# Ranks by bf16 counts, a last block sent from two buffers, and the experts' first steps made beside the last sends, in an eight-layer kernel

## The diff under test

It has four parts. (1) In `rank` the triangle, the ones and the marks of the chosen experts become bf16 (all are zeros and ones); the product that adds the base stays fp32 and is issued first, before the marks are there. (2) In the attention the last block's second copy is sent from a buffer of its own (`twin`), so nothing waits for the first copy to land; one small GpSimd operation (`space`) stands between the two, and one is put before the last four sends of `phase_between` as well. (3) Shares (`shift`, `exps`, `weigh`, `gap_exps`, `share`) move from the experts' first tiles to the end of the phase before, and ScalarE there runs one Silu on a spare column. (4) The first three weight copies and the first four row addresses are made there too.

```diff
 def rank(self, pe, b, out):
-    pe.wait_ge(e["chosen"].sem, e["chosen"].at(b))
     if b:
         pe.wait_ge(e["places"].sem, e["places"].at(b - 1))
-    pe.matmul(out, k.w["const"]["upinc"], self.both..., start=True, stop=False, ...)
+    else:
+        pe.wait_ge(e["chosen"].sem, e["chosen"].at(0))
+    pe.matmul(out..., k.w["const"]["ident"], row4(self.base, 5), start=True, stop=False, ...)
+    pe.wait_ge(e["chosen"].sem, e["chosen"].at(b))
+    pe.matmul(out, self.upto, self.both..., start=False, stop=False, ...)      # upto, ones, both: bf16
     for t in range(4):
-        pe.matmul(out[:, 8 * t + 8:40]..., self.ones, row4(self.both[:, t, :], 4 - t), ...)
-    pe.matmul(out..., k.w["const"]["ident"], row4(self.base, 5), start=False, stop=True, ...).then_inc(ranked)
+        ins = pe.matmul(out[:, 8 * t + 8:40]..., self.ones, row4(self.both[:, t, :], 4 - t), stop=(t == 3), ...)
+    ins.then_inc(e["ranked"].sem, 1)

+def name_last(self, dve):                       # VectorE, in the attention's last steps
+    dve.tensor_copy(self.names[:, last], self.no[:, 0, last])
+    dve.tensor_copy(self.twin_names, self.no[:, 1, last])
+def make_twin(self, act):
+    act.activation(self.twin[:, :, 0:P], self.kept[:, self.tl(NBLK - 1), 0:P], ACT.Copy).then_inc(second_named)
+def send_last(self, pool):
+    pool.wait_ge(e["places"].sem, e["places"].at(b))
+    self.send(pool, b, 0)
+    self.space(pool)
+    pool.wait_ge(o["second_named"].sem, o["second_named"].at(0))
+    for j in range(4):
+        pool.indirect_dma_start(self.rows, ...self.place[:, 1, t:t + 1]..., self.twin[:, j, :], None)...
+def space(self, pool):
+    pool.tensor_tensor(two[2][:, 0, :], two[1][:, 0, :], self.k.neghalf[:, 0:4], ALU.pow)

 # attention, GpSimd
-            for n, blk in ((1, NBLK - 2), (0, NBLK - 1), (1, NBLK - 1)):
-                sort.name(pool, blk, n)
-                sort.send(pool, blk, n)
+            sort.name(pool, NBLK - 2, 1)
+            sort.send(pool, NBLK - 2, 1)
+            sort.send_last(pool)
 # attention, ScalarE and VectorE, after the last logits
+            sort.make_twin(act); sort.exps(act); sort.first_weights(act)
...
+            sort.shift(dve)
             sort.tables(dve, k.scr)
+            sort.weigh(dve); sort.share(dve)

+    def first_rows(sp):                         # SyncE, at the end of the phase before
+        sp.wait_ge(tables_made)
+        for j in range(4):
+            firsts.append(sp.value_load(d.table[0:1, 1, j:j + 1], ...))
+    def first_weights(act):
+        act.wait_ge(arrive, 16 * pieces)
+        act.wait_ge(tables_made)
+        for j in range(3):
+            keep_weights(act, j)
+        d.gap_exps(act)
+        act.activation(k.neghalf[:, 63:64], k.neghalf[:, 60:61], ACT.Silu)

 # phase_sorted_experts: SyncE, ScalarE, VectorE
-            row = sp.value_load(d.table[0:1, 1, j:j + 1], ...)
+            row = firsts[j] if j < 4 else sp.value_load(d.table[0:1, 1, j:j + 1], ...)
-            if j == 2: d.exps(act)
-            if j == 5: d.gap_exps(act)
-            if there(j + 3): keep_weights(j + 3)
+            if 3 <= j + 3 < SORTED: keep_weights(act, j + 3)
-        d.shift(dve)
-            if j == 4: d.weigh(dve)
-            if j == 8: d.share(dve)

 # phase_between: VectorE, ScalarE, GpSimd
+        d.shift(dve)
         d.tables(dve, k.scr[:, 3400:])
+        d.weigh(dve); d.share(dve)
+        d.exps(act); d.first_weights(act)
             if 0 <= b - 2 < NBLK:
+                if b == NBLK + 1:
+                    d.space(pool)
                 pool.wait_ge(d.e["second_named"].sem, d.e["second_named"].at(b - 2))
                 d.send(pool, b - 2, 1)
```

More of the change, by code:

```diff
@@ L457, in phase_linear_attention @@
         (512,), (512,), (512,), (512,), (2, 512), (4, 128), (4, 129), (2, 144), (4, 16), (4, 128), (512,), base=k.scr2)
-    ones_set = k.sem("ones_set")
+    ones_set = k.signals(1, constants_set=1)["constants_set"]
     heads16 = cst["bd8"].rearrange("p (h d) -> p h d", d=8)[:, :, 0]
@@ L475, in pool @@
     def pool(pool):
-        pool.memset(vb[:, :, 128:129], 1.0).then_inc(ones_set, 1)
+        pool.memset(vb[:, :, 128:129], 1.0).then_inc(ones_set.sem, 1)
         pool.wait_ge(k.arrive["l0"], 16)
@@ L489, in pe @@
         pe.wait_ge(k.arrive["l0"], 16)
-        pe.wait_ge(ones_set, 1)
+        pe.wait_ge(ones_set.sem, ones_set.at(0))
         def sums(b):
@@ L1230, in sp @@
             heads_out(sp, c)
+        if sort:
+            sort.first_rows(sp)
     def pool(pool):
@@ L1459, in pe @@
                 pe.wait_ge(e["proj_read"].sem, e["proj_read"].at(b - 1))
+                pe.wait_ge(ln.e["logits_read"].sem, ln.e["logits_read"].at(b - 2))
                 sort.rank(pe, routed(b), count)
@@ L1467, in pe @@
         if sort:
+            pe.wait_ge(ln.e["logits_read"].sem, ln.e["logits_read"].at(BATCH - 1))
             sort.rank(pe, NBLK - 1, count)
@@ L1542, in act @@
         keep_logits(BATCH - 1)
+        if sort:
+            sort.make_twin(act)
+            sort.exps(act)
+            sort.first_weights(act)
     def dve(dve):
@@ L1576, in dve @@
                 sort.prepare(dve)
+            if sort and (b, s) == (BATCH, 1):
+                sort.name_last(dve)
             if has(nat_of(b, s)[0]):
@@ L1597, in dve @@
             sort.places(dve, NBLK - 1, count)
+            sort.shift(dve)
             sort.tables(dve, k.scr)
+            sort.weigh(dve)
+            sort.share(dve)
     front(Opening(project, high, low, heads_out))
@@ L1629, in phase_delta_inputs @@
         (512,), (512,), (2, 512), (2, 512), (1024,), (16,), (16,), (2, 2), (2,))
-    means_set, bias_turned = k.sem("means_set"), k.sem("gate_bias_turned")
+    means_set, bias_turned = k.signals(1, constants_set=1)["constants_set"], k.sem("gate_bias_turned")
     def cols(it):
@@ L1653, in pe @@
         ins.then_inc(bias_turned, 1)
-        pe.wait_ge(means_set, 1)
+        pe.wait_ge(means_set.sem, means_set.at(0))
         def project(it):
@@ L1713, in gate @@
                            bias=bias[:, n:n + 1]).then_inc(e["gate_kept"].sem, 1)
-        act.wait_ge(means_set, 1)
+        act.wait_ge(means_set.sem, means_set.at(0))
         for it in range(-1, NBLK):
@@ L1747, in dve @@
         dve.tensor_copy(bias, ps[:, 7, 0:2 * P].rearrange("p (n c) -> p n c", c=P)[:, :, 0])
-        dve.drain().then_inc(means_set, 1)
+        dve.drain().then_inc(means_set.sem, 1)
         dve.wait_ge(k.arrive["l2a"], 16)
@@ L2328, in phase_mix_inputs @@
     c, sg, zg, u, share, wr, br, hl = k.carve((2, 512), (512,), (2, 512), (2, 512), (32, 5), (5,), (5,), (3, 32))
-    router_set = k.sem("router_set")
+    router_set = k.signals(1, constants_set=1)["constants_set"]
     wo = attention_buffers(k)[3]
@@ L2346, in pe @@
     def pe(pe):
-        pe.wait_ge(router_set, 1)
+        pe.wait_ge(router_set.sem, router_set.at(0))
         def project(it):
@@ L2438, in dve @@
         dve.tensor_tensor(wo, wo, w["ls1"], ALU.mult)
-        dve.drain().then_inc(router_set, 1)
+        dve.drain().then_inc(router_set.sem, 1)
         def conv(it):
@@ L2492, with __init__ @@
 class Dispatch:
-    def __init__(self, k, rows, weights, soft, factor=None):
+    def __init__(self, k, rows, weights, soft, desk, factor=None):
         self.k, self.rows, self.weights, self.soft, self.factor = k, rows, weights, soft, factor
         self.e = k.signals(NBLK, chosen=1, ranked=1, places=1, **(dict(named=1, second_named=1) if soft else {}))
-        self.once = k.signals(1, shifted=1, prob_exp=1, **(dict(gap_ready=1, gap_exp=1) if soft else {}))
+        self.once = k.signals(1, shifted=1, prob_exp=1, tables_made=1,
+                              **(dict(gap_ready=1, gap_exp=1) if soft else dict(second_named=1)))
         self.sent = [k.signals(NBLK // 2, **{"scatter_%d" % n: 64})["scatter_%d" % n] for n in range(4)]
@@ L2505, in __init__ @@
         self.names = self.kept.bitcast(I32)[:, :, P:P + 1].rearrange("p t a -> p (t a)")
-        self.ones = k.combine.rearrange("p t c -> p (t c)")[:, 0:P]
+        halves = k.combine.rearrange("p t c -> p (t c)")[:, 0:P].bitcast(BF16)
+        self.ones, self.upto = halves[:, 0:P], halves[:, P:2 * P]
         self.place = k.small.bitcast(I32)[:, 64:128].rearrange("p (n t) -> p n t", t=TILES)
@@ L2513, in __init__ @@
         self.no, self.at8 = name.bitcast(I32), at8.bitcast(mybir.dt.uint32)
-        self.down, self.gap, self.r = k.carve((TILES, 8), (TILES,), (TILES,), base=self.room)
+        self.both = self.both.rearrange("p t n -> p (t n)").bitcast(BF16)[:, 0:40].rearrange("p (t n) -> p t n", n=8)
+        self.down, self.gap, self.r, self.twin = k.carve((TILES, 8), (TILES,), (TILES,), (4, P + 1), base=desk)
+        self.twin_names = self.twin.bitcast(I32)[:, :, P:P + 1].rearrange("p t a -> p (t a)")
         self.top8 = k.logits[:, :, 8:16]
@@ L2528, in prepare @@
         dve.memset(self.ones, 1.0)
+        dve.tensor_copy(self.upto, self.k.w["const"]["upinc"])
```

(64 more changed lines are left out.)

## The computation

```python
def moe(x, Wg, W1, W2, W3):                       # seventh layer
    probs = softmax(flat @ Wg)
    topp, topi = top_k(probs, 2)
    topp = topp / (sum(topp) + 1e-08)
    for e in range(8):
        h = silu(flat @ W1[e]) * (flat @ W3[e])
        out = out + cw[:, e:e + 1] * (h @ W2[e])  # cw: topp at the two chosen experts

def ffn(x, router, gate, up, down):               # eighth layer
    probs = softmax(x @ router)
    weights, indices = top_k(probs, 2)
    norm_weights = softmax(weights)               # a second exponential
    # silu(x @ gate[e]) * (x @ up[e]) @ down[e], summed with norm_weights
```

## Baseline

| | us |
|---|---|
| median of three runs | 1954.23 (1953.79 to 1958.02) |
| the profiled execution, its own time | 1938.5 |
| its span in the profile | 1936.6 |
| TensorE busy in the span | 1553.0 (80%) |
| VectorE busy | 1149.6 (59%) |
| ScalarE busy | 848.9 (44%) |
| GpSimd busy | 566.5 (29%) |
| rows sent for the seventh layer | from 1301.6 to 1534.2 of the span |
| rows sent for the eighth layer | from 1682.2 to 1777.4 of the span |

### Its profile

One profiled execution on the slowest core, in us unless ns is written; L12 is line 12 of the kernel. 1 busy time (PEld: TensorE's weight loads), 2 busy tenths in 40 slices (PEclk: granted clock), 3 DMA queues, 4 the chain that ended last, 5 costly groups with the idle time before them and its releaser, 6 DMA issues. The chain is left out here.

```text
span 1936.6 us, 47083 instructions
## 1 busy us (share of the span) xinstructions
PE 1553.0 (80%) x16783; PEld 1151.5 (59%) x16783; DVE 1149.6 (59%) x3230; ACT 848.9 (44%) x1634; POOL 566.5 (29%) x782
## 2 busy tenths in 40 slices
PE   5789899999788888789997867888988399342992
PEld 3645566666455655578886645455555299342992
DVE  5746577777466656536553558688886264462443
ACT  2422355655411114434442326466666288000883
POOL 4111011111111112433211221113333356375564
PEclk9989799999899998799997979699999599555996
DMA  4000222222089400000001000222321143221234
GB/s 180 1 2 4 70 59 57 56 56 57 1 261 325 154 1 1 1 3 4 3 3 50 19 1 5 71 65 78 82 75 48 35 128 112 70 78 43 84 91 147
DMA packets 84686, 125.01 MB, mean 65 GB/s; under 512 B 17328, under 2 KB 70576, under 8 KB 82928
## 3 DMA queue, kind: packets, MB, share of 16 engines
q1 hardware_dynamic: 75824, 104.30, 18.5%
q0 software_dynamic: 8640, 17.78, 2.6%
HBM read 67.47 MB, written 55.59 MB: 64 GB/s over the span
## 5 line engine op out<-in xcount | busy, mean ns | idle before, releaser
L1551 DVE TENSOR_REDUCE small<-ps 128x8 f32<-128x1024 f32 (+1 forms) x256 | 311.9, 1223 | 104.4 <-PE ps L1337 70.4
L1478 ACT ACTIVATE scr<-ps 128x1024 f32<-128x1024 f32 x256 | 262.0, 1023 | 207.5 <-PE ps L1312 120.8
L244 POOL TENSOR_TENSOR rstd<-vare,neghalf 128x4 f32<-128x4 f32 (+1 forms) x72 | 63.2, 878 | 410.2 <-DVE vare L223 409.6
L2852 POOL DMA_INDIRECT results<-scr x142 | 136.0, 957 | 109.2 <-DVE scr L2839 54.2
L1350 PE MATMUL ps<-scr 128*32 128x256 f32 x2048 | 166.5, 398 | 0.2 <-ACT scr L1478 0.2
L1299 PEld LDWEIGHTS ps<-scr_r 32*128 32x128 f32 x1024 | 79.0, 187 | 135.8 <-ACT scr L1478 69.5
L2770 PE MATMUL ps<-scr 128*128 128x128 f32 x1136 | 154.3, 280 | 1.2 <-ACT scr L2797 1.2
L1299 PE MATMUL ps<-scr_r 32*128 32x256 f32 x1024 | 131.4, 334 | 22.7 <-ACT scr L1478 13.6
L2770 PEld LDWEIGHTS ps<-scr 128*128 128x128 f32 x1136 | 142.6, 197 | 1.6 <-issue 1.6
L1330 PE MATMUL ps<-scr_r 32*128 32x256 f32 x1024 | 134.4, 343 | 10.1 <-DMA scr_r<-scr_r 5.7
L2832 DVE TENSOR_TENSOR scr<-ps,scr 128x256 f32<-128x256 f32 x142 | 60.2, 424 | 123.8 <-ACT scr L2818 115.9
(11 more groups left out here) (410 smaller groups left out, 3564.9 us busy)
## 6 DMA issues: line engine op xcount, KB each, us to landing
scr_r<-scr_r SPq DMA_DIRECT2D x512, 64.0 KB
rows_m<-kinds SPq DMA_DIRECT2D x8, 2064.0 KB, 30.3
rows_f<-kinds SPq DMA_DIRECT2D x8, 2064.0 KB, 74.9
scr<-results SPq DMA_DIRECT2D x32, 256.0 KB
scr<-rows_m SPq DMA_DIRECT2D x71, 64.5 KB
scr<-rows_f SPq DMA_DIRECT2D x71, 64.5 KB
scr<-in_l3m SPq DMA_DIRECT2D x1, 3072.0 KB, 9.8
results<-scr POOLq DMA_INDIRECT x142, 2.3
```

What stands on the lines that cost most here:

```text
L1478: act.activation(PT[:, g % 2, 2 * x:2 * x + 2, :], ps[:, 4:6, :], ACT.Exp).then_inc(e["prob_ready"].sem, 1)
L1551: dve.tensor_reduce(nf[:, half, 0:blocks, at:at + 2].rearrange("p q a -> p a q"), ps[:, 2 * (p % 2):2 * (p % 2) + 2, :].rearrange("p a (q ...
L2852: pool.indirect_dma_start(results, bass.IndirectOffsetOnAxis(ap=names[:, j % IN, P:P + 1], axis=0), y[:, j % OUT, :], None).then_inc(store ...
```

## On the chip

New time over old: 0.9848, so faster.

The changed kernel took 1924.4 us in the median of four executions (1921.01 to 1933.14), the kernel before beside it 1954.9 us (1953.79 to 1958.02): a ratio of 0.9848, 95% interval 0.9811 to 0.9886. Timed again later, seven executions of the changed kernel had a median of 1927.24 us and ten of the kernel before 1946.7 us: 0.9909, interval 0.9873 to 0.9944.

A forecast was written before the change was run, and what follows sets the result against it. TensorE was taken to bound the attention, and GpSimd's sends the phase between the experts. Savings of 5 + 2.5 + 4 + 5.5 + 4.5 + 2, about 23 us, were taken as 21 for overlap: 1933 us, range 1921 to 1946.

The forecast's parts named there:

- the sum's six terms: Attention rank 5 us, attention end 2.5, row addresses 4, exponentials 5.5, rank between the expert phases 4.5, queue there 2.
- the way to 1960 us: Slower case: first dispatch gets a 5 us queue, moved ScalarE work outlasts the sends, attention gains nothing; slower given 0.04.
- 4 us for row addresses: Heads of both expert phases: four addresses read ahead, instead of before each row load, save 2 us in each phase.
- 5.5 us for the exponentials: First tiles of the expert phases: moving exponentials and their table loads saves 1.5 us in the first, 4 in the second.
- the forecast's term of 1.5 us: First expert phase: moving the exponential, with its two table loads of 1.28 us, out of the first tiles saves 1.5 us.
- a faster rank pays only in the first two or three blocks and before the last sends: Between the expert phases: GpSimd's eight sends fill the 11.67 us period, so a rank 1.6 us shorter saves only 4.5 us.
- That cuts the queue to under 1 us: End of the phase between: a 1.2 us GpSimd operation cuts the 5.27 us queue, two to one; 2 us net mean.
- 0.7 us saved per block, 5 us over seven: Attention, TensorE's rank: five of six two-pass fp32 products become one bf16 pass each, saving this time.

## Afterwards

### Why the prediction was right, and where it was not

The forecast was 21 us less than 1954 us, in a range of 1921 to 1946 us. Measured were 1924.4 and, again, 1927.24 us, so the time lies where it was said to, and the second comparison's distance, 19.5 us, is nearly the forecast's. Part of that is luck: two of the sum's six terms, 7 of its 23.5 us, did not come (the attention and the queue, below), the attention even lost some 3 us, and the tail behind the last send of results happened to be 1.4 us shorter. By stages and attention together the change is worth some 16 us, by the means of the second comparison 17.8. Of the way to 1960 us that the forecast named, only the last part came, an attention that gains nothing: the queue at its end grew to 1.03 us and not to 5, and the moved work made the stages before the barriers no longer (putting the shares back alone left them at 20.32 and 110.53 us, against 19.73 and 110.77).

**The main cause.** Work that stood on the path behind two barriers now runs beside sends that had to be waited for anyway. Over the two profiles after, the first expert phase is 3.9 us shorter (131.78 to 127.85 us in the mean) and the second 7.0 us (150.81 to 143.84): 10.9 of the 19.8 us by which the stages after the last logits fell. Up to the start of the last send of results, which leaves out the tail, it is 4.3 and 5.6 us. Counted so, putting the shares back alone made the two phases 2.8 and 2.9 us longer, and putting the first weight copies and row addresses back alone 2.9 and 1.3 us; these do not add up to the whole in either phase. The rest came from the phase between the experts, 5.4 us, by the shorter rank (5.1 us back with the rank in fp32), and from the end of the attention, 3.4 us, by the second buffer (3.1 us back with one buffer).

**The heads of the expert phases: right in the sum, wrong in the parts.** The forecast had 4 us for row addresses, 2 in each phase, and 5.5 us for the exponentials, 1.5 in the first and 4 in the second: 9.5 together, against 9.9 without the tails. With the shares put back the exponentials came out at 2.8 and 2.9 us. In the first phase the forecast's term of 1.5 us took two table loads of 1.28 us as partly hidden; there they were lost in full, on the engine that each tile waits for, as TensorE needs only 1.45 us for a tile. In the second phase four loads (5.1 us) cost 2.9 us, where 4 were forecast; which work hid the rest was not looked into.

**The phase between the experts: right in kind.** It said that the sends of GpSimd fill the period, and that a faster rank pays only in the first two or three blocks and before the last sends, 4.5 us. Two periods became 2.0 and 2.5 us shorter (10.98 to 8.98 and 10.95 to 8.47 us between the turns of successive blocks), the third not at all (11.84 and 11.86). Before the last block's sends GpSimd's wait fell from 1.33 to 0.30 us. The shortening of the rank was taken too small, 1.6 us for the 2.5 us that VectorE's wait fell (2.87 to 0.39), since the base product, issued ahead, left the path as well.

**"That cuts the queue to under 1 us": wrong.** Believed by two to one was that one GpSimd operation ahead of the last four sends shortens the 5.27 us queue at the barrier. It stayed 5.27 us, and the operation took 1.04 us. What spoke for the belief was the attention's end, where four sends after a pause left a queue of only 0.38 us; but the pause there was a copy with a drain, and the drain is what counted. With a drain in the operation's place the queue was 0.38 us and the drain itself 5.4 us, with under 1 us gained. Nor was it the last twelve sends in a row that made the queue, as the forecast had it, but all 64 since the drain before. The step that failed credited the wrong one of two things that stood side by side.

**"0.7 us saved per block, 5 us over seven" in the attention (the seventh layer, which the forecast calls the third): wrong.** TensorE's rank there did get 1.0 us shorter in a block (1.46 to 0.45 us from its first product to the next product of other work), but two batches took 34.57 us at an unchanged clock where they had taken 34.52 to 34.60: behind the rank TensorE waits for VectorE's places, and it waited 1.20 us there in place of 0.41. VectorE in turn begins the places only behind a reduction of its own (1.2 us), so a rank that is ready sooner lies waiting. That TensorE was the bound (it is busy some 90% of the stretch) was true of the stretch but not of the few microseconds around the rank. Over its first twelve intervals between batches the attention even lost 3.0 and 3.5 us in the two profiles, as the last section tells.

**The size of the first comparison.** 30.5 us is not all the change's. The stages show 19.65, the second comparison 19.5 at equal mean clocks. For the kernel before, spans of 1933.6 us at a mean granted clock of 0.894 and 1955.7 us at 0.879 were seen on one chip: some 1.5 us for a thousandth of clock, with the program unchanged.

### What to carry to other kernels

What an engine does first behind a barrier (table loads, addresses read from memory, first copies) belongs beside the last transfers before it, if its inputs are there: here it was worth some 10 us, and the phases before got no longer by it. A shorter step pays only as far as the next wait: look who is waited for right behind it, not at the busy share of the stretch. Where the time of one program moves by 20 us with the granted clock, compare stages of the trace with equal clocks, look how much a stage differs between kernels that do not differ in it (here 2.5 us), and time both kernels often.

### What was not expected of the hardware

**GpSimd's drain costs by the indirect sends before it.** Since the last drain 4, 12, 64 and 71 sends were made; the queue at the barrier, behind the landing of the last send, then took 0.38, 1.03, 5.27 and 5.84 us. From 12 to 64 that is 4.24 / 52 = 0.082 us for a send, from 64 to 71 0.081. An operation of another kind between them did not change it. A drain while sends were still in flight cost more: it held the next send 2.08 us behind four sends and 5.69 us behind 60, the usual 0.30 us in both.

**With a shorter rank the attention lost clock.** The batches are counted by ScalarE's copy of each turned batch. In the kernel before, and in the changed kernel with its rank put back to fp32, every interval between successive batches from the second to the twelfth took 16.66 to 16.69 or 17.83 to 17.94 us. In all six profiles with the bf16 rank (the changed kernel twice, and four variants that keep the rank) two to four of these intervals were 0.7 to 1.9 us longer than their like in the same profile, 3.1 to 4.7 us in all; in each the clock falls 2 to 5 us behind a rank. One such place in the changed kernel (its second profile), in stretches of 2 us: start:end, length, busy us (count) of PE, PEld, DVE, ACT, POOL, then PE's granted clock, DMA share, GB/s.

```profile
1328.00:1330.00 2.00, 1.85 (x35) 1.23 (x29) 2.00 (x4) 1.02 (x1) 1.58 (x2) 1.00 0.13 33
1330.00:1332.00 2.00, 0.81 (x12) 0.36 (x10) 1.73 (x6) 1.19 (x2) 0.00 (x0) 0.98 0.47 131
1332.00:1334.00 2.00, 2.00 (x21) 1.20 (x14) 1.16 (x2) 0.55 (x2) 0.86 (x4) 0.50 0.42 105
1334.00:1336.00 2.00, 2.00 (x12) 1.06 (x12) 0.66 (x1) 1.19 (x2) 0.01 (x1) 0.66 0.14 34
```

TensorE's wait in that place:

```profile
1331.39 0.41 PE L264 MATMUL ps<-w_const,XT 128*128 128x128 f32 x2 [1.20 <-issue]
```

The same place in the kernel before, and the wait there:

```profile
1328.50:1330.50 2.00, 2.00 (x28) 1.63 (x22) 2.00 (x4) 1.02 (x1) 1.57 (x2) 1.00 0.13 33
1330.50:1332.50 2.00, 1.59 (x30) 0.89 (x22) 1.73 (x6) 0.99 (x2) 0.00 (x0) 1.00 0.47 131
1332.50:1334.50 2.00, 2.00 (x24) 1.21 (x16) 1.74 (x2) 1.43 (x3) 0.87 (x4) 1.00 0.42 104
...
1331.87 0.41 PE L264 MATMUL ps<-w_const,XT 128*128 128x128 f32 x2 [0.41 <-issue]
```

The 1.20 us wait behind the rank falls into the second stretch of the changed kernel, in which TensorE is busy 0.81 us; the granted clock then goes from 1.00 to 0.50, from the level of 2.4 to that of 1.2 GHz, and is at 1.00 again from 1336 us on. In the kernel before, the fp32 passes fill part of that wait and the clock stays at 1.00. The Trainium skill ("TensorE: Matmul & The Clock Gate", section "What's actually happening") says that the gate follows how busy TensorE has recently been; these rows agree. No run kept the fp32 rank in the attention alone with the bf16 rank between the experts, so that this is the rank's doing is not shown: it rests on eight profiles, two against six, and what such a mix would take was not tried.

**The end of the attention varied more than anything that was changed.** Its last three intervals took 42.43 us in the kernel before, 50.11 and 41.93 us in the two profiles of the changed kernel, and 56.98 us with the rank back in fp32; over the eight profiles they lie between 39.3 and 57.0 us. The clock is the difference: in the kernel with the fp32 rank it fell to 0.50 at 1471.2 us, 2 us behind a rank, and stayed there for 20 us, where the kernel before ran at 1.00. So the fp32 rank is no safeguard either, and these intervals hold 8 of the 12.8 us by which the two profiles of the changed kernel differ. Why the clock falls there in some executions and not in others stays open.
